# First attention of a hybrid transformer block: blocks of half the queries and four heads instead of groups of four heads, and GpSimd's side work in short pieces

### Which function is being tuned?

```python
x = x + attn_a(layernorm(x)); x = x + ffn(layernorm(x))      # B, T, C = 2, 1024, 128
x = x + attn_b(layernorm(x)); x = x + ffn(layernorm(x))

def attn_a(x):                                               # H = 16 heads of D = 8
    q = (x @ Wq + bq).reshape(B, T, H, D)
    kv_latent = gelu(x @ Wkd + bkd)
    kv = (kv_latent[..., :32] + kv_latent[..., 32:]) @ Wku + bku
    k, v = kv[..., :C].reshape(B, T, H, D), kv[..., C:].reshape(B, T, H, D)
    attn = einsum('bqhd,bkhd->bhqk', q, k) / sqrt(D)
    attn = softmax(where(causal, attn, -inf), axis=-1)
    return einsum('bhqk,bkhd->bqhd', attn, v).reshape(B, T, C) @ Wo + bo

def ffn(x):                                                  # 64 experts, 6 of them for each token
    h = silu(einsum('th,eih->eti', x, eg_w)) * einsum('th,eih->eti', x, eu_w)
    return shared(x) + einsum('eti,ehi,te->th', h, ed_w, comb)
```

### What does the change do?

The unit of the first attention is a block: half the queries (512) and four heads, so eight blocks, the four of the first half of the queries ahead of the four of the second. A block of the first half needs only the first half of the keys: 10 banks of exponentials and 10 units of maxima, one of the second half 26 and 26. The pieces of maxima are packed so that a unit fills its bank. Each block has its turn of maxima and of output; the output sums of successive blocks lie in two banks in turn. The first three batches of weights are converted ahead of the first exponential, the others after set steps. GpSimd subtracts the weights one pair at a time (384 columns instead of 1,152), between selections, and the reordering of a group is cut into parts that are likewise put between selections. VectorE's reordering of the last group stays as it was, and so does the second attention. The core of the diff, without its empty lines; what it removes is the class CausalScores and the parts of attention_phase for `later` and `aside`, which stand above:

```diff
@@ -143,9 +143,8 @@
                 project_first(nc, phase("project1", scope), w, xnT, v_group, q_flat, q_stack, k_stack, bank,
                               (first_loaded, 16 * (len(first) - 1)))
             with ExitStack() as scope:
-                attention_phase(nc, phase("attention1", scope), CausalScores(w, q_stack, k_stack), w, v_group,
-                                attn_first, bank, later=(later_loaded, len(later)),
-                                aside=(ins["experts"], wh, wl, x_tok))
+                causal_attention(nc, phase("attention1", scope), w, q_stack, k_stack, v_group, attn_first, bank,
+                                 (later_loaded, 16 * (len(later) + 1)), (ins["experts"], wh, wl, x_tok))
         w |= {key: keep(f"w_{key}", shape, dt) for key, (_, shape, dt) in second.items()}
         with ExitStack() as layer:
             xh, xl = (layer.enter_context(nc.sbuf_tensor(s, [P, T], F16)) for s in ("xh", "xl"))
...
+class CausalBlocks:
+    HALF = KT // 2
+    def __init__(self, q_stack, k_stack):
         self.q_stack, self.k_stack = q_stack, k_stack
+    def blocks(self):
+        return [(half, g) for half in range(2) for g in range(NG)]
+    def columns(self, half):
+        return slice(half * BANK, (half + 1) * BANK)
+    def max_row(self, b):
+        half, g = self.blocks()[b]
+        return [self.q_stack[PITCH1 * h + ROWS1:PITCH1 * h + ROWS1 + 1, g, h, self.columns(half)] for h in range(HG)]
+    def units(self, half):
         units = []
         for h in range(HG):
+            if half:
+                units += [[(h, i, 0, BANK, 0, False)] for i in range(self.HALF)]
+            for some in ([3], [0, 2]):
+                col, pieces = 0, []
+                for i in some:
+                    n = (i + 1) * P
+                    pieces.append((h, i, half * BANK, n, col, True))
+                    col += n
+                units.append(pieces)
+            if h % 2:
+                units.append([(h - 1, 1, half * BANK, 2 * P, 0, True), (h, 1, half * BANK, 2 * P, 2 * P, True)])
         return units
+    def steps(self, half):
+        h4 = range(HG)
+        first = half * self.HALF
+        before = [[[(h, j, 0, BANK, 0)] for h in h4] for j in range(first + 1)]
+        return before + [[[(h, first + 1, P, BANK, 0), (h, first + 3, 3 * P, BANK, 3 * P)] for h in h4],
+                         [[(h + x, first + 2, 2 * P, BANK, 2 * P * x) for x in range(2)] for h in h4[::2]]]
+def causal_attention(nc, ph, w, q_stack, k_stack, v_group, attn_tok, bank, later, aside):
+    ident = w["ident"]
+    plan = CausalBlocks(q_stack, k_stack)
+    blocks, HALF = plan.blocks(), plan.HALF
+    NB = len(blocks)
+    MR = HG * HALF
+    scale = D ** -0.5 / QS ** 2
+    S_BANKS, ST_BANKS, O_BANK = 3, 3, 6
+    LAG, AHEAD, RATE = 2, 14, 1.3
+    PROBS = LAG + 2
+    JUNK = S_BANKS + ST_BANKS
+    prob = ph.sb("prob", [P, PROBS, HG, BANK], F32)
...
+    BATCH = 3
+    CONVERTED_AFTER = (None, None, None, 1, 4, 7, 11, 14, 18, 22, 25)
+    LOADED_AFTER = (None, None, None, 0, 0, 1, 2, 3, 4, 5, 5)
+    BATCHES = len(CONVERTED_AFTER)
+    raw = ph.sb("raw_weights", [P, 2, BATCH * 3 * P], F32)
...
+    def cost(n):
+        return sum(4 if len(some) == HG else 2 for some in [steps[n][2]]) + len(steps[n][2])
+    order = [("S", 0, u, 0) for u in range(len(plan.units(0)))] + [("MT", 0, 0, 0)]
+    todo = []
+    for b in range(1, NB):
+        todo += [("S", b, u, 0) for u in range(len(plan.units(blocks[b][0])))] + [("MT", b, 0, 0)]
+    span = sum(cost(n) for n in range(NS)) / RATE
+    done, passed = 0, 0.0
+    def catch_up(needed=0):
+        nonlocal done
+        upto = max(needed, min(len(todo), int(AHEAD + (len(todo) - AHEAD) * passed / span)))
+        some = todo[done:max(done, upto)]
+        done = max(done, upto)
+        return some
+    order += catch_up()
+    for n in range(NS + LAG):
+        items = [("ST", n, i, 0) for i in range(len(steps[n][2]) if n < NS else 0)]
+        if n >= LAG:
+            items[2:2] = [("PV", n - LAG, 0, 0)]
+            if n - LAG - 1 in last_step:
+                items.append(("ON", steps[n - LAG - 1][0], 0, 0))
+        for item in items:
+            first = item[0] == "ST" and steps[n][0] and steps[n][1] == 0
+            order += catch_up(todo.index(("MT", steps[n][0], 0, 0)) + 1 if first else 0)
+            order.append(item)
+            passed += {"ST": 1, "PV": 4, "ON": 1}[item[0]]
+    order.append(("ON", NB - 1, 0, 0))
...
+            def load(k):
+                if k >= 2:
+                    sp.wait_ge(raw_low, BATCH * (k - 1))
+                sp.dma_start(raw[:, k % 2, :], experts[:, k * BATCH * 3 * P:(k + 1) * BATCH * 3 * P])\
+                    .then_inc(raw_loaded[k % 2], 16)
+            for k in range(BATCHES):
+                if LOADED_AFTER[k] is None:
+                    load(k)
+            for b in range(NB):
+                sp.wait_ge(slot_free, number["MT", b, 0, 0] + 1)
+                for h, row in enumerate(plan.max_row(b)):
+                    sp.dma_start(row, max_neg[h * HALF:(h + 1) * HALF, b, :]).then_inc(max_loaded[b], 16)
+                for k in range(BATCHES):
+                    if LOADED_AFTER[k] == b:
+                        load(k)
...
+                    b, s, some = steps[a]
+                    half, g = blocks[b]
+                    if s == 0 and b >= 2:
+                        pe.wait_ge(o_ready, b - 1)
+                    pe.wait_ge(exp_done, exps_before[a + 1])
+                    if selects_before[a + 1]:
+                        pe.wait_ge(selected, selects_before[a + 1])
+                    parts = [[(h, i, j, q0, q1, col) for i, segs in enumerate(some) for h, j, q0, q1, col in segs if j == jj]
+                             for jj in dict.fromkeys(j for segs in some for _, j, *_ in segs)]
+                    for part in parts:
+                        for h, i, j, q0, q1, col in part:
+                            last = nc.tensor.matmul(
+                                bank(O_BANK + b % 2)[32 * h:32 * h + 32, q0:q1], v_group[:, j, g, h, :],
+                                prob[:, a % PROBS, i, col:col + q1 - q0], start=j == 0,
+                                stop=a in last_step, skip_group_check=True)
+                    last.then_inc(pv_done, 1)
...
+            def copy_out(b):
+                act.wait_ge(pv_done, last_step[b] + 1)
+                if b >= 2:
+                    act.wait_ge(slot_full, number["ON", b - 2, 0, 0] + 1)
+                nc.scalar.activation(o_sum[:, b % 2, :], bank(O_BANK + b % 2), ACT.Copy).then_inc(o_ready, 1)
+            def convert(k):
+                act.wait_ge(raw_loaded[k % 2], 16 * (k // 2 + 1))
+                nc.scalar.activation(raw[:, k % 2, :], raw[:, k % 2, :], ACT.Copy, scale=WS).then_inc(raw_times, 1)
+                act.wait_ge(raw_times, k + 1)
+                nc.scalar.activation(high_of(k), raw[:, k % 2, :], ACT.Copy).then_inc(raw_high, 1)
+            for k in range(BATCHES):
+                if CONVERTED_AFTER[k] is None:
+                    convert(k)
+            for n, (b, s, some) in enumerate(steps):
+                width = sum(q1 - q0 for _, _, q0, q1, _ in some[0])
+                if n >= PROBS:
+                    act.wait_ge(pv_done, n - PROBS + 1)
+                for i in range(len(some)):
+                    t = exps_before[n] + i
+                    act.wait_ge(st_full, t + 1)
+                    nc.scalar.activation(prob[:, n % PROBS, i, 0:width], bank(S_BANKS + t % ST_BANKS)[:, 0:width],
+                                         ACT.Exp, scale=scale).then_inc(exp_done, 1)
+                if n - LAG in last_step:
+                    copy_out(steps[n - LAG][0])
+                for k in range(BATCHES):
+                    if CONVERTED_AFTER[k] == n:
+                        convert(k)
+            copy_out(NB - 1)
...
+            for j in range(n):
+                times(kept(g, j), j, SEL + j)
+                if j % 2:
+                    yield
+            for j in range(1, n):
+                times(kept(g, n - 1 + j), j, UNSEL + j)
+                last = times(kept(g, 2 * n - 2 + j), 0, SEL + j)
+                if j < n - 1:
+                    yield
+            last.then_inc(moved[1], 1)
+            yield
...
+            def split(k, i):
+                pool.wait_ge(raw_high, k + 1)
+                e = k * BATCH + i
+                nc.gpsimd.tensor_tensor(wl[:, e, :], raw[:, k % 2, i * 3 * P:(i + 1) * 3 * P], wh[:, e, :], ALU.subtract)\
+                    .then_inc(raw_low, 1)
+            def order_group(g):
+                pool.wait_ge(slot_free, number["ON", NG + g, 0, 0] + 1)
+                yield from own_order(pool, g)
+            pool.wait_ge(*later)
+            nc.gpsimd.tensor_tensor(x_tok[:, :, :], x_tok[:, :, :],
+                                    w["bo"][:, :].rearrange("p (o c) -> p o c", o=1).broadcast_to([P, KT, C]),
+                                    ALU.add)
```

(67 more changed lines are left out.)

173 lines of the change are left out of this document (added).

### Where does the old version spend its time?

How to read it: one execution, slowest core, us unless ns; L and a number is a source line. 1 busy time by engine, 2 the same in 40 slices (tenths; PEclk the granted TensorE clock), 3 DMA queues, 4 the chain that set the end, 5 groups by cost and what they waited for, 6 DMA issues and landing times. The chain is left out here.

```text
span 534.9 us, 7984 instructions; the slowest of 8 cores (532.1 to 534.9 us)
## 1 busy us (share of the span) xinstructions
PE 439.7 (82%) x2615; PEld 209.7 (39%) x2615; DVE 343.3 (64%) x945; ACT 305.3 (57%) x562; POOL 200.9 (38%) x242
## 2 busy tenths in 40 slices
PE   1968699999889575999999999958457898865996
PEld 0321133333223362444444444424222544433885
DVE  5499999999400248697566655554787788116664
ACT  2760089999888243446555555535614865854564
POOL 9010016586845110455555555533400110210564
PEclk9976799999999767899999999996975999996898
DMA  5442002222100007100000000000010000000000
GB/s 126 129 108 57 1 1 90 89 90 89 47 0 1 1 1 205 39 1 1 0 2 0 2 0 1 0 2 0 1 39 1 0 2 1 1 2 1 2 1 12
DMA packets 9465, 15.32 MB, mean 29 GB/s; under 512 B 2096, under 2 KB 6576, under 8 KB 9104
## 3 DMA queue, kind: packets, MB, share of 16 engines
q1 hardware_dynamic: 9424, 14.81, 10.2%
HBM read 13.06 MB, written 0.13 MB: 25 GB/s over the span
## 5 line engine op out<-in xcount | busy, mean ns | idle before, releaser
L1085 ACT ACTIVATE prob_attention<-ps 128x512 f32<-128x512 f32 (+1 forms) x224 | 115.0, 593 | 56.6 <-PE ps L1031 56.1
L1585 POOL TENSOR_TENSOR hl_moe<-hidden_moe,hh_moe 128x512 f16<-128x512 f32 (+1 forms) x99 | 98.8, 998 | 100.8 <-ACT hh_moe L1431 99.7
L1431 ACT ACTIVATE hh_moe<-hidden_moe 128x512 f16<-128x512 f32 (+1 forms) x99 | 55.4, 559 | 83.5 <-DVE hidden_moe L1551 81.8
L1551 DVE TENSOR_TENSOR hidden_moe<-ps,gated_moe 128x512 f32<-128x512 f32 (+1 forms) x96 | 57.9, 603 | 62.4 <-DVE gated_moe L1543 48.6
L1006 PE MATMUL ps<-k_stack,q_stack 128*128 128x512 f16 (+3 forms) x304 | 84.1, 358 | 15.0 <-DVE k_stack L1199 3.5
L1031 PE MATMUL ps<-q_stack,k_stack 128*128 128x256 f16 (+3 forms) x352 | 73.1, 302 | 4.0 <-ACT prob_attention L1085 3.2
L1228 POOL TENSOR_SCALAR_AFFINE_SELECT prob_attention<-prob_attention 128x512 f32<-128x512 f32 x48 | 29.5, 635 | 121.9 <-ACT prob_attention L1085 121.9
L1260 PE MATMUL ps<-xl,wh 128*128 128x512 f16 (+1 forms) x198 | 70.9, 358 | 1.9 <-PEq L226 1.7
L1261 PE MATMUL ps<-xh,wl 128*128 128x512 f16 (+1 forms) x198 | 70.8, 358 | 0.0
L1262 PE MATMUL ps<-xh,wh 128*128 128x512 f16 (+1 forms) x198 | 70.5, 356 | 0.0
L1177 DVE TENSOR_REDUCE half_max_attention<-ps 128x1 f32<-128x512 f32 x96 | 62.5, 685 | 1.3 <-PE ps L1006 0.7
(11 more groups left out here) (150 smaller groups left out, 552.8 us busy)
## 6 DMA issues: line engine op xcount, KB each, us to landing
raw_weights_attention<-in_experts SPq DMA_DIRECT2D x11, 576.0 KB, 3.7
w_pick<-in_pick SPq DMA_DIRECT2D x1, 1024.0 KB, 13.8
q_stack<-q_flat SPq DMA_DIRECT2D x16, 64.0 KB, 2.0
w_k_decay<-in_k_decay SPq DMA_DIRECT2D x1, 960.0 KB, 10.3
w_b_wu<-in_b_wu SPq DMA_DIRECT2D x1, 864.0 KB, 6.8
x_first<-in_x SPq DMA_DIRECT2D x2, 256.0 KB, 3.9
x_tok<-in_x_own_order SPq DMA_DIRECT2D x1, 512.0 KB, 15.0
w_b_wq<-in_b_wq SPq DMA_DIRECT2D x1, 512.0 KB, 4.1
```

The source lines that it names most:

```text
L1085: nc.scalar.activation(prob[:, n % PROBS, h, 0:width], bank(S_BANKS + t % ST_BANKS)[:, 0:width], ACT.Exp, scale=scores.scale).then_inc(exp ...
L1431: nc.scalar.activation(hh[:, u % RING, :], hidden[:, u % RING, :], ACT.Copy).then_inc(high_done, 1)
L1551: nc.vector.tensor_tensor(hidden[:, u % RING, :], turn_bank("P", u)[:, 0:width], gated[:, u % RING, :], ALU.mult)\
L1585: nc.gpsimd.tensor_tensor(hl[:, u % RING, :], hidden[:, u % RING, :], hh[:, u % RING, :], ALU.subtract)\
```

### What were the times without the change?

| | |
|---|---|
| time, median of 3 runs | 536.77 us (536.05 to 537.28) |
| time of the profiled execution | 536.63 us |
| its span, slowest core (2) | 534.9 us |
| spans of the 8 cores | 532.1 to 534.9 us |
| granted clock, mean of the cores | 0.895 to 0.905 |
| busy PE / DVE / ACT / POOL | 439.7 / 343.3 / 305.3 / 200.9 us |

### What was expected?

The prediction took VectorE as the limit once the idle front is shortened. Its terms, 9 + 1 + 1.5 - 2, made about 9 us less, forecasting 527.5 us, range 519 to 535.

### What happened to the run time?

Slower: a run takes 2.2% more time than it did.

The changed kernel takes 548.43 us where the one before takes 536.41; the ratio is 1.0223, with a 95% interval of 1.0209 to 1.0237. The profiled execution took 547.95 us, its slowest core (4) a span of 545.9 us. Everything is lost in the first attention: TensorE begins the next phase at 198.6 us instead of 185.9.

A forecast was written before the change was run, and what follows sets the result against it.

The forecast's parts named there:

- the earlier start: First attention: exponentials start sooner, the last near 168 us instead of 177; 9 us of gain.
- GpSimd's short pieces I count as nothing.: GpSimd in the first attention: no gain counted, since its selections have at most 22 busy us of 39.6 to share.
- The first row maximum near 45 us, the first exponential at 51 to 53: Front of the first attention: row maximum near 45 us instead of 61.1, first exponential 6.8 us later.
- VectorE's maxima end near 143 us: First attention: 102 us of maxima plus 3 for four more turns end near 143 us.
- TensorE's share: First attention: TensorE must fit 125 busy us into some 132 instead of 142; a 2 us loss.
- The last stage, 39 exponentials in 25 us: After the last maxima: 39 exponentials at 0.65 us take 25 us, so the last ends near 168 us.
- One output turn less, 1.5 us: End of the first attention: one output turn is gone, a gain of some 1.5 us.
- TensorE's wait of 2.7 us on the copy of the sums: First products: two alternating output banks remove most of this 2.7 us wait; 1 us of gain counted.
- The other side, 541 us by turns that are not hidden behind the small blocks: First attention: eight turns, each up to 6.8 us, not hidden; ScalarE stands at four; 541 us; slower had 0.08.

### Why was the prediction wrong?

I had forecast 527.5 us, with 9 us less for the earlier start as the main term (all terms add up to 9.5), and got 548.43. The main cause of the slowdown is a hold on SyncE that comes from spreading GpSimd's short pieces over three steps: with the three pieces of a batch done together in one step, and everything else of the change kept, the kernel took 537.55 us, 10.9 less. The other 10 us to the forecast are the gain of the earlier start, which the stretch behind it used up.

**"GpSimd's short pieces I count as nothing." This is the step that failed.** I priced the pieces by what they might save its selections, and left out who waits for the last of them. SyncE issues the loads of raw weights and the rows of negated maxima in one order, and a load waits until the batch two back is subtracted. With the three pieces in one step this is done one step after the conversion; spread over three steps it is done two steps later. Block 2's rows were ready near 64 us and issued at 72.8, block 3's near 72.7 and issued at 88.5; TensorE stood 4.0 and 4.3 us for them. With four buffers for the raw weights instead of two, so that the loads hardly wait, and the pieces still spread, the kernel took 537.87 us: it is the hold, not the pieces as such. Where the turns of the maxima were placed two units later in TensorE's order, pieces in one step were again 11.5 us faster than pieces spread (540.03 against 551.53). The kernel before has the same coupling: there SyncE waits 62.0 us for GpSimd between 56 and 205 us, and two of its sets of rows also leave right behind a load:

```profile
81.65 6.33 SPq L972 DMA_DIRECT2D raw_weights_attention<-in_experts  x2
88.03 2.70 SPq L980 DMA_DIRECT2D q_stack<-max_neg_attention  x4
94.61 21.82 SPq L972 DMA_DIRECT2D raw_weights_attention<-in_experts  x4
116.48 2.69 SPq L980 DMA_DIRECT2D q_stack<-max_neg_attention  x4
```

But these rows, ready at 87.50 and 114.40 us, are held for only 0.5 and 2.1 us, and their first scores are made at 93.12 and 124.09, 5.6 and 9.7 us after they were ready. After the change TensorE wants the rows of blocks 2 and 3 no sooner, 9.3 and 16.0 us after they are ready. But they are held for 8.9 and 15.8 us, and land 4.4 and 4.5 us after they are issued; that is too late by the 4.0 and 4.3 us for which TensorE stood. With the pieces in one step they are held for 3.2 and 5.0 us. So the time left between rows and scores had not shrunk; the hold had grown.

**The first row maximum near 45 us, the first exponential at 51 to 53, with the old 6.8 us between them.** The row maximum came at 45.3 and the exponential at 55.6, 10.3 us behind it. ScalarE waited 4.2 us for the third batch of weights, ended its conversion near 53.8 and then took 1.28 us for an ACT_TABLE_LOAD; TensorE had the turn of block 1, at 53.5, ahead of the first scores, at 54.94. The front still gained 12.3 us.

**VectorE's maxima end near 143 us.** They ended at 167.7, and at 155.7 with the pieces in one step, where the hold is gone. This is the second step that failed, by 12.7 us: I let VectorE run on at its old pace; the 102 us that I gave its maxima were time elapsed, of which it was busy 96.4. With the pieces in one step it is busy 84% in the stretch from the first exponential to the last maximum, where it was 94%; it is idle for 16.4 of 100.4 us, where it was idle for 4.6 of 71.8:

```profile
55.60:156.00 100.40, 88.95 (x599) 32.54 (x598) 84.01 (x275) 75.71 (x128) 43.32 (x67) 0.97 0.15 42
156.00:181.00 25.00, 22.26 (x163) 6.79 (x167) 0.83 (x3) 19.96 (x39) 12.86 (x29) 1.00 0.00 1
```

(Stretches of the kernel with the pieces in one step: the length, busy us of TensorE, its weight loads, VectorE, ScalarE and GpSimd, then the granted clock.) The front had been idle for ScalarE alone: before, TensorE did 23.6 and VectorE 29.2 busy us in it, now 12.3 and 15.7. So 11 us of TensorE and 14 of VectorE moved into the stretch where both were above 93%. I had put 2 us on TensorE's share of that. From the same kernel, leaving out half the columns of the 64 unmasked score units on TensorE alone gave 3.0 us (534.55), on VectorE alone 3.7 (533.89), on both 6.2 (531.38): both engines share in the pace, and neither had the room I gave it. The rest of the missing 10 us I can't assign. One more wait can be ruled out: block 4's turn stands three entries before its first scores in TensorE's order, and costs TensorE 3.2 us even with the pieces in one step. With the maxima placed earlier in that order this wait was gone and the last row maximum came at 149.3 us instead of 155.7; but 52 exponentials were left behind it instead of 38, and the kernel took 537.66 and 538.25 us in the two executions that can be compared, no less. The end of the maxima alone did not set the end of the stage, as my sum had it.

**The last stage, 39 exponentials in 25 us.** Right within some 2 us: 38 are left, and the last starts 22.7 us after the last row maximum. **One output turn less, 1.5 us.** Right: from the last exponential's start to the next phase on TensorE 8.2 us where it was 9.7. TensorE's wait of 2.7 us on the copy of the sums is gone from the list of waits, of which I had counted 1; what it was worth was not measured.

**The other side, 541 us by turns that are not hidden behind the small blocks.** It named the place, but not the cause, and was too small. ScalarE did stand ahead of the first exponentials of blocks 2, 3 and 4, for 4.0, 4.1 and 3.7 us, and for 1.8 us at the turn of block 5; but the first two, which the one-step pieces and the four buffers took away, came from SyncE and not from the turns. Each long one was followed by another, of 3.0, 2.2 and 3.1 us, which the last section looks at.

### What carries over to other kernels?

SyncE only issues transfers, and here it issued them strictly in its own order, with one waiting load in front of rows that were ready. Before an operation is cut up or moved, follow its last piece to the load that waits for it, and see what stands behind that load in the same queue. The time from when a small transfer is ready to its first use is the hold that can stay hidden: compare that time with the hold and the transfer together, here 9.3 us with 8.9 and 4.4. And an idle front is only worth its length if the engines that worked in it have room later: add their busy time to the stretch that takes it up before counting the gain.

### What did the runs show that I had not expected?

A wait of TensorE of some 4 us cost more than itself. In the changed kernel, around blocks 2 and 3 (busy us of TensorE, its weight loads, VectorE, ScalarE and GpSimd; the clock is the third figure from the right):

```profile
73.20:77.30 4.10, 0.09 (x2) 0.05 (x2) 1.17 (x4) 0.75 (x2) 1.51 (x2) 0.78 0.51 145
77.30:80.00 2.70, 2.70 (x15) 0.70 (x19) 0.69 (x1) 1.08 (x2) 0.00 (x0) 0.50 0.03 6
80.00:83.00 3.00, 3.00 (x22) 1.31 (x15) 1.84 (x6) 0.94 (x2) 0.00 (x0) 0.62 0.00 0
83.00:88.70 5.70, 5.48 (x41) 2.12 (x38) 5.23 (x17) 5.05 (x9) 3.62 (x5) 1.00 0.00 0
88.70:93.00 4.30, 0.01 (x1) 0.00 (x1) 1.21 (x4) 0.95 (x2) 1.51 (x2) 0.95 0.44 138
93.00:96.00 3.00, 3.00 (x19) 0.88 (x19) 0.69 (x1) 1.08 (x2) 0.00 (x0) 0.51 0.00 0
```

After it stood from 73.2 to 77.3 us, TensorE works at a granted clock of 0.50, its lower level of 1.2 GHz, and is back at 1.00 in the stretch from 83.0; after the wait that ends at 93.0 it starts at 0.51. The Trainium skill describes this in "TensorE: Matmul & The Clock Gate", section "HAM oscillation — how this bites in real kernels", for a matmul kernel that waits for a transfer before each piece of work: every piece then starts at the lower clock. The trace agrees for both waits.

With GpSimd's pieces in one step neither wait is there, and the clock is 1.00 from 66 to 92.9 us:

```profile
73.00:77.00 4.00, 3.95 (x35) 1.57 (x37) 3.49 (x11) 3.01 (x7) 3.04 (x4) 1.00 0.01 4
```

The order of TensorE's work is the same in both kernels, so the price of the low clock can be read. From the first scores of block 2 to its last took 7.9 us after the wait (77.26 to 85.18) and 5.9 without it (73.03 to 78.95); for block 3 it was 7.1 (93.00 to 100.09) and 6.2 (82.41 to 88.57). ScalarE ran out of scores in that time and waited 3.0 and 2.2 us, where with the pieces in one step it waited 1.0 us at the same place. So two waits of together 8.3 us came to about 11, which is what the change of the pieces gave back.

A piece of 384 columns took GpSimd 0.91 us where a batch of 1,152 in one operation took 2.38, so the pieces also cost it 0.35 us more per batch. With the pieces in one step this extra time is still there, and the kernel is 10.9 us faster, so it is no part of that cause.
